# Projection and normalisation stage of a graph kernel: each step of a chunk one round later, weighing first in VectorE's round, and the bias as three bf16 rows in one matmul

### What is the reference?

```python
def _gat_layer(x, src, dst, ea, et, Ws, Wd, a_s, a_d, We, ae, te, Wo, bo, b, lg, lb):
    ...                                         # attention over the edges
    out = jax.ops.segment_sum(msg, dst, num_segments=N).reshape(N, D)
    out = out @ Wo + bo + b
    mu = out.mean(-1, keepdims=True)
    var = out.var(-1, keepdims=True)
    out = (out - mu) / jnp.sqrt(var + EPS_LN) * lg + lb
    return out + x

def _bn_relu(x, g, bvec, relu=True):
    mu = x.mean(0)
    var = x.var(0)
    x = (x - mu) / jnp.sqrt(var + EPS_BN) * g + bvec
    return jnp.maximum(x, 0.0) if relu else x
```

### Which lines change?

1. The rounds. DVE's round becomes weigh(c+1), stats(c-1), factors(c-2), finish(c-4): weighing comes first, and finish is one round later. ACT normalises tile n-15 and squares tile n-25 in the place of tile n. PE adds the sums of tile n-27. POOL and SP do shift_h(c-4) and load_h(c-4). Every loop gets one or two rounds more.
2. The bias. It is split into three bf16 rows (the sum rounded to bf16, the rounded rest, the rounded rest of that) on partitions 0, 32 and 64 of a zeroed tile of 65 partitions, and one bf16 matmul with 65 rows of ones adds them. Both bias vectors are therefore loaded three times, behind a memset, and DVE splits the sum in seven operations behind weigh(0).

```diff
+    SUMMED = 5 * CT + 2
...
-        bias = sb("bias", [1, 2, D])
+        bias = sb("bias", [65, 2, D])
+        bias16 = sb("bias16", [65, D], BF16)
+        ones16 = sb("ones16", [65, P], BF16)
...
-                sp.dma_start(bias[:, 0, :], w[f"bo{l}"].rearrange("(o n) -> o n", o=1)).then_inc(w_ready, 16)
-                sp.dma_start(bias[:, 1, :], w[f"b{l}"].rearrange("(o n) -> o n", o=1)).then_inc(w_ready, 16)
+                sp.wait_ge(bias_zeroed, 1)
+                for q in (0, 32, 64):
+                    sp.dma_start(bias[q:q + 1, 0, :], w[f"bo{l}"].rearrange("(o n) -> o n", o=1)).then_inc(w_ready, 16)
+                    sp.dma_start(bias[q:q + 1, 1, :], w[f"b{l}"].rearrange("(o n) -> o n", o=1)).then_inc(w_ready, 16)
...
+                def split_bias():
+
+                    dve.wait_ge(w_ready, 112)
+                    dve.wait_ge(bias_zeroed, 1)
+                    bi.link(v.tensor_tensor(bias[:, 0, :], bias[:, 0, :], bias[:, 1, :], ALU.add))
+                    bi.link(v.tensor_copy(bias16[:], bias[:, 0, :]))
+                    bi.link(v.tensor_tensor(bias[:, 1, :], bias[:, 0, :], bias16[:], ALU.subtract))
+                    bi.do(v.tensor_copy(bias16[32:64, :], bias[32:64, 1, :]))
+                    bi.link(v.tensor_copy(bias16[64:65, :], bias[64:65, 1, :]))
+                    bi.link(v.tensor_tensor(bias[64:65, 0, :], bias[64:65, 1, :], bias16[64:65, :], ALU.subtract))
+                    v.tensor_copy(bias16[64:65, :], bias[64:65, 0, :]).then_inc(bias_ready, 1)
+                v.memset(bias[:], 0.0).then_inc(bias_zeroed, 1)
+                bi.do(v.memset(ones16[:], 1.0))
                 weigh(0)
-                dve.wait_ge(w_ready, 48)
-                v.tensor_tensor(bias[:, 0, :], bias[:, 0, :], bias[:, 1, :], ALU.add).then_inc(bias_ready, 1)
-                weigh(1)
-                for c in range(1, NCK + 3):
+                split_bias()
+                for c in range(NCK + 4):
+                    if c + 1 < NCK:
+                        weigh(c + 1)
+                    if 0 <= c - 1 < NCK:
+                        stats(c - 1)
                     if 0 <= c - 2 < NCK:
                         factors(c - 2)
-                    if 0 <= c - 3 < NCK:
-                        finish(c - 3)
-                    if c - 1 < NCK:
-                        stats(c - 1)
-                    if c + 1 < NCK:
-                        weigh(c + 1)
+                    if 0 <= c - 4 < NCK:
+                        finish(c - 4)
...
-                    nc.tensor.matmul(psO[q][:], m.ones[0:1, :], bias[0:1, 0, :], start=True, stop=False)
+                    nc.tensor.matmul(psO[q][:], ones16[:], bias16[:], start=True, stop=False)
...
-                        if 0 <= n - 4 * CT < NT:
-                            sums(n - 4 * CT)
+                        if 0 <= n - SUMMED < NT:
+                            sums(n - SUMMED)
...
-                        if 0 <= n - 2 * CT < NT:
-                            normalise(n - 2 * CT)
                         if 0 <= n - 3 * CT < NT:
-                            square(n - 3 * CT)
+                            normalise(n - 3 * CT)
+                        if 0 <= n - 5 * CT < NT:
+                            square(n - 5 * CT)
```

More of the change, by code:

```diff
@@ L1467, in phase_project_norm @@
     par_ready = sem("rows_loaded")
+    bias_zeroed = sem("bias_zeroed")
+    bias_step = sem("bias_step")
     bias_ready = sem("bias_ready")
@@ L1540, in _ @@
                 load_h(1)
-                for c in range(2, NCK + 3):
+                for c in range(2, NCK + 4):
                     if c < NCK:
                         load_x(c)
-                    if 2 <= c - 3 < NCK:
-                        load_h(c - 3)
+                    if 2 <= c - 4 < NCK:
+                        load_h(c - 4)
             @block.gpsimd
@@ L1561, in _ @@
                 place_edges(pool, nc, m, d, placed, first, 2 * PLACED_PROJECT)
-                for c in range(2, NCK + 3):
+                for c in range(2, NCK + 4):
                     if c < NCK:
                         carried_rows(c)
-                    if 2 <= c - 3 < NCK:
-                        shift_h(c - 3)
+                    if 2 <= c - 4 < NCK:
+                        shift_h(c - 4)
                     if c < NCK:
@@ L1578, in _ @@
                 bch = Chain(dve, bn_step)
+                bi = Chain(dve, bias_step)
                 def weigh(c):
@@ L1670, in _ @@
                 pe.wait_ge(bias_ready, 1)
-                for c in range(NCK + 4):
+                for c in range(NCK + 6):
                     for t in range(CT):
@@ L1711, in _ @@
                 copy_turned(0)
-                for c in range(NCK + 3):
+                for c in range(NCK + 5):
                     for t in range(CT):
```

### What did one profiled run look like?

How to read it: one execution, slowest core, us unless ns; L and a number is a source line. 1 busy time by engine, 2 the same in 40 slices (tenths; PEclk the granted TensorE clock), 3 DMA queues, 4 the chain that set the end, 5 groups by cost and what they waited for, 6 DMA issues and landing times. The chain is left out here.

```text
span 7714.7 us, 103020 instructions
## 1 busy us (share of the span) xinstructions
PE 5501.5 (71%) x21382; PEld 3803.1 (49%) x21383; DVE 4562.5 (59%) x9626; ACT 1960.2 (25%) x6454; POOL 4805.4 (62%) x4886
## 2 busy tenths in 40 slices
PE   5768999977699999675677778995565554565550
PEld 2235565544566555454666664443444443444440
DVE  5357777777577777767344443223444456666667
ACT  0036666632366666332000001110000001000002
POOL 0017777765477777655777776777777733777750
PEclk8578999986889999866555557997777777777775
DMA  0075455522345545223111112433333323333322
GB/s 17 25 164 143 136 135 135 136 73 63 122 133 135 135 134 137 59 66 91 31 31 31 31 31 76 125 118 103 105 105 105 105 87 117 106 105 105 105 76 69
DMA packets 431408, 733.88 MB, mean 95 GB/s; under 512 B 112552, under 2 KB 278777, under 8 KB 429718
## 3 DMA queue, kind: packets, MB, share of 16 engines
q0 software_dynamic: 212352, 484.47, 24.0%
q1 hardware_dynamic: 217510, 246.12, 10.5%
q10 hardware_dynamic: 1348, 1.21, 0.0%
HBM read 610.03 MB, written 121.40 MB: 95 GB/s over the span
## 5 line engine op out<-in xcount | busy, mean ns | idle before, releaser
L746 POOL DMA_INDIRECT at_x<-table,at_idx x1664 | 1575.6, 947 | 587.8 <-issue 525.6
L821 PE MATMUL at_psO<-at_x,at_main 128*128 128x273 f32 x3328 | 1032.2, 434 | 157.3 <-DVE agg L1011 156.7
L1242 POOL DMA_INDIRECT order<-pay,pos x784 | 823.1, 1050 | 391.1 <-issue 245.0
L2789 PE MATMUL so_psO<-source_ring,so_hot 128*128 x1664 | 603.8, 540 | 489.2 <-issue 381.4
L2771 POOL DMA_INDIRECT source_ring<-gated_rows,so_idx x784 | 749.0, 955 | 286.5 <-issue 232.7
L2023 POOL DMA_INDIRECT conv_x<-conv_table,conv_idx x784 | 755.7, 964 | 263.7 <-issue 238.7
L2198 PE MATMUL rel_psO<-rel_ring,rel_hot 128*128 x1664 | 596.6, 536 | 449.4 <-issue 257.6
L2179 POOL DMA_INDIRECT rel_ring<-rel_table,rel_idx x784 | 741.3, 946 | 250.5 <-issue 237.9
L821 PEld LDWEIGHTS at_psO<-at_x,at_main 128*128 128x128 f32 x3328 | 606.3, 200 | 529.7 <-issue 412.1
L1011 DVE TENSOR_TENSOR agg<-agg,at_psO 128x273 f32 x1664 | 725.7, 436 | 221.6 <-DVE agg L1011 169.3
L2789 PEld LDWEIGHTS so_psO<-source_ring,so_hot 128*128 128x128 f32 x1664 | 458.9, 283 | 634.0 <-issue 531.4
(11 more groups left out here) (487 smaller groups left out, 8292.5 us busy)
## 6 DMA issues: line engine op xcount, KB each, us to landing
at_place<-places SPq DMA_DIRECT2D x208, 256.0 KB, 3.7
rel_table<-cr_rows SPq DMA_DIRECT2D x50, 1024.0 KB
at_x<-table,at_idx POOLq DMA_INDIRECT x1664
pj_x<-table SPq DMA_DIRECT2D x20, 640.0 KB, 4.2
order<-pay,pos POOLq DMA_INDIRECT x784, 2.1
conv_x<-conv_table,conv_idx POOLq DMA_INDIRECT x784, 2.4
rel_ring<-rel_table,rel_idx POOLq DMA_INDIRECT x784, 2.7
source_ring<-gated_rows,so_idx POOLq DMA_INDIRECT x784, 2.8
```

Source lines behind the costliest of these rows:

```text
L746: pool.indirect_dma_start(x[b][:, j, 0:TABW], None, d.table[0:NR, :], bass.IndirectOffsetOnAxis(ap=idx[b][:, j:j + 1], axis=0)).then_inc(x ...
L821: ins = nc.tensor.matmul(psO[j % BANKS][:, 0:AGG], main[b % 2][:, j, :], x[b][:, j, 0:AGG], start=True, stop=True)
L1242: pool.indirect_dma_start(d.order[0:TP * P, :], bass.IndirectOffsetOnAxis(ap=m.pos[:, t:t + 1], axis=0), m.pay[:, t, :], None).then_inc(pl ...
L2789: ins = nc.tensor.matmul(psO[j][:, 0:K], hot[b][:, j, :], x[:, bass.ds(ts[j] * K, K)], start=True, stop=True)
```

### How fast was the old version?

| what | us |
|---|---|
| median of 3 runs | 7712.72 (7710.42 to 7715.18) |
| the profiled execution, its own time | 7716.48 |
| its span in the trace | 7714.7 |
| the stage, layer 1, 1768.1 to 2002.5 of the span | 234.4 |
| the stage, layer 2, 3291.4 to 3525.2 of the span | 233.8 |
| busy in layer 1's stage: PE, DVE, ACT, POOL | 192.3, 153.4, 80.0, 118.6 |

### What was predicted before the run?

It took a closed DVE-PE-ACT-DVE loop of 20.65 us as the bound. Start, rounds, last tile and drain ended the stage 48.2 us sooner, 96.4 over two layers: 7616 us from 7712.7, range 7585 to 7655.

### Did it help?

Faster: a run takes 1.2% less time than it did.

The changed kernel takes 7617.27 us, median of 4 runs (7610.64 to 7622.94); beside it the kernel before took 7711.57 us (7707.02 to 7715.18, 4 runs). The ratio is 0.9878, 95% interval 0.9861 to 0.9895: faster by 94 us. The forecast was 7616. The profiled execution has a span of 7617.4 us.

A forecast was written before the change was run, and what follows sets the result against it.

The forecast's parts named there:

- The loop over the root: DVE's ten waits for ACT's square root, 56.3 us, would fall under 10 us per layer, only in the drain.
- one closed loop: DVE waits for PE and ACT, then PE for DVE: a single loop of 20.65 us makes the stage.
- The middle round: DVE's round once the loop is open: 11.5 us own work plus POOL holds of 2.6 and 2.35, 16.4 us.
- Start and early rounds: Layer 1 weighing ends: second at 1810.2, fifth at 1843.2, sixth at 1857.1, ninth at 1906.3.
- Last tile kept: From the ninth weighing's end to the last tile kept: 16.5 us, six cheaper bias products saving 2.8 from 19.3.
- The drain: From the last tile kept to the stage's end: unchanged at 31.2 us, with 27 and 36 as ends.
- A: POOL's two operations mostly miss DVE's two-input operations: middle rounds of 13.4 us instead of 16.4, 7590 us; chance 9%.
- B: Denser DVE work slows POOL's five indirect DMAs from 7.5 to 11.9 us, POOL becomes the bound: 7652 us; 11%.
- The sentence on the two rules: Whether two-input DVE operations block POOL's DMA descriptors (7652 us) or let them through (7616); no profile row separates them.
- C: PE's clock never rises from 0.50 and PE becomes the bound: 12.1 us gained per layer, 7688 us; chance 7%.
- D: PE's clock stays low and the bf16 bias matmul costs as much as the f32 pair: slower, 7764 us; 4%.
- E: Another wait, for turned tiles or sums, closes the loop at its old length: no gain, 7712 us; chance 3%.

The follow-up runs named there:

- e1: Kernel before with only the new bias, its rounds and order unchanged; 7698.12 us, ratio 0.9969 to the kernel before.
- e9: Kernel before with the new bias and POOL's carried-rows operation cut to one tile of five from the third chunk on; 7672.88 us, ratio 0.9941.
- e10: Kernel before, old bias, with POOL's carried-rows operation cut to one tile of five from the third chunk on; 7705.59 us, ratio 0.9985.
- e3: Changed kernel with every lag as before, keeping the new bias and DVE's weighing-first order; 7706.30 us, ratio 0.9981 to the kernel before.
- e5: Changed kernel with POOL's shift of h cut to one tile of five; 7587.01 us, ratio 0.9830 to the kernel before.
- e6: Changed kernel with POOL's shift of h and weighing of carried rows both given to DVE; 7577.50 us, ratio 0.9818 to the kernel before.
- e11: Changed kernel with the shift of h on DVE, carried rows on POOL for the first two chunks and DVE afterwards; 7563.77 us, ratio 0.9801.
- e2: Changed kernel with the old one-row f32 bias, all new rounds and order kept; 7664.75 us, ratio 0.9929 to the kernel before.

### Why was the prediction right, point by point?

- **The loop over the root, and that it goes.** Right: 56.3 us of waiting became none, less than the 10 allowed. But "one closed loop" was wrong. A second one through POOL, 20.65 us against 20.3, ruled the round (e1, e9, e10), and a third stood ready over ACT's squares, 18.7 us without the hold by POOL's carried rows and 20.6 with it (e3). The sentence that carried_rows fell largely into DVE's idle time was a misreading of the same kind: so it is in the round of the earlier trace rows, but in the rounds around it carried_rows holds the finish for 2.9 us (4.36 at 1873.40, 4.38 at 1914.72). The forecast survived because the change makes every lag longer as well; by the prediction's text alone, weighing first would have sufficed, and it does not.
- **The middle round, 16.4 us.** Measured 16.1. The terms: own work 11.5 (11.4 measured), the shift's hold 2.6 (2.58), the hold of carried_rows 2.35 (2.15). Charging carried_rows in full was right: its hold is there in e5 too, where the shift's is down to 0.41, and gone in e6.
- **Start and early rounds.** In the trace after, the stage begins 2.10 us earlier in the span (POOL's first operation at 1766.14 against 1768.24); with that added W(5) is at 1841.2 (1843.2 predicted), W(6) at 1857.3 (1857.1) and W(9) at 1905.7 (1906.3). Inside this two errors cancel: the first round with a finish took 16.1 and not 13.9, since both of POOL's operations hit at once, and W(2) came 2 us early. The 1.2 us for four more DMAs hardly came: POOL's second carried_rows, which waits for the parameter rows, started 0.2 us later. Splitting the bias took 4.7 us and not 2.6, because the last of its copies stood 2.41 us beside that same carried_rows; as predicted, this put off W(1) (by 2.2 us) and not W(2).
- **Last tile kept.** W(9) + 14.6 instead of + 16.5. The prediction gave the tiles only the bias's 0.47; a tile with sums took 2.06 us at full clock (1864.39 to 1866.45) instead of 2.77, that is 0.71 less: 0.50 from the bias, 0.09 from the turn, 0.11 from the product. The term was 2.8 us and should have been 4.7.
- **The drain, 31.2 us.** Measured 34.3 (1918.15 to 1952.48), 3.1 longer and inside the bound of 36. The part that was not seen is again the path through h:

```profile
1929.84 6.22 POOL L1562 TENSOR_TENSOR pj_h<-pj_h,pj_par 128x1280 f32<-128x1280 f32 x2 [7.54 <-DMA pj_h<-in_x]
```

```profile
1933.29 4.12 DVE L1623 TENSOR_TENSOR agg<-agg,pj_h 128x1280 f32<-128x1280 f32 x1 [2.88 <-POOL pj_h L1562]
```

  The load of h waits for the finish two chunks earlier, POOL's shift for the load, and DVE's last but one finish for the shift: 2.88 us of waiting and 2.6 of holding. In e11, without that shift, the same stretch is 32.4 us (1895.3 to 1927.7). The early W(9) and last tile (0.6 and 1.9 us) and the late drain (3.1) nearly cancel: the stage took 186.4 us against 186.2.
- **The time, and luck in it.** The sum is closer than its parts. Layer 2 gave 45.9 us and not 48.2, so the two stages gave 93.9 and not 96.4. The rest of the program, which is the same code, took 3.4 us less in this trace (spans less stages: 7246.5 before, 7243.1 after), within what it differs by from trace to trace. That 7617 stands beside 7616 is thus partly luck; beside the later runs the same kernel took 7628.07, a ratio of 0.9885.
- **PE.** "About 2.64 us a tile in tiles without sums, clock 0.50" was wrong in its clock: it rose within the first tiles (the product took 1.92 us at 1780.22 and 1.03 at 1783.85), and 1.20 us a tile was the rule. This only made PE's slack larger. Price of the bias step: 0.15 predicted, 0.12 measured. The clock does drop after a gap, as forecast: after 3.93 us of idle time the tile at 1903.64 took 4.1 us, and the next but one was at full clock.
- **The rivals.** A (POOL misses DVE) fell: two held operations in every middle round. B (indirect DMAs slowed by a denser DVE) fell: the five took 7.6 us of a round (1884.75 to 1892.33) against 7.4 before. The sentence on the two rules thus has its answer: the Trainium skill's page "SBUF — State Buffer", section "Who interferes with whom", infers that two-input operations of VectorE let GpSimd's descriptors through, and here only some of the DMAs grew from 0.96 to 1.2 us. The same page, section "SBUF: two separate sides", says that of a VectorE operation with two inputs in SBUF and a GpSimd operation that reads SBUF the first to start holds the shared ports for its whole instruction. The rows of the round above agree: both held operations started 0.55 to 0.59 us after POOL's and ended 1.35 us after its end. C (the clock never rises) fell by the tables by windows; D needed over 0.62 us for the new matmul at the lower clock, and it took 0.21 (1780.01 to 1780.22). E fell in the changed kernel, but it is what e3 does.
- **What each part is worth.** The prediction charged the bias at 2.8 us a layer in all and called PE's time in the stretch without sums free. In truth the changed kernel without the new bias is 0.4 to 0.5% slower (e2), some 34 to 39 us, because PE stays at 0.50 and becomes the bound. The forecast assumed the new price and so was not hurt, but its account of what the bias is for, 5.6 us in both layers, was too small by a factor of six or seven.

What stays open: why the clock does not rise in the tiles without sums when their bias matmul has a single row. PE is recorded as busy without a gap in that time (20.00 of 20 us in e2), so recorded idleness is not the reason. No run varied the number of rows between 1 and 65. No lag was changed alone. Nor was an extra buffer for h tried, which would take the load of h out of the second loop without cutting work.

### What carries over to other kernels?

When a loop over two engines is found, look for others of the same length before pricing its opening: here three passed through the same VectorE round (over the root, over the load of h with GpSimd, over ACT's squares), and each half of the change alone ended at 20.7 us again, each time with GpSimd's hold in it. The engine with the longest wait need not stand in the longest loop. An operation given to GpSimd to relieve VectorE is no relief where VectorE runs two-input operations without gaps: it cost 2.15 and 2.58 us of VectorE's time for work that VectorE does in 1.49, and taking it back gave 0.66% (both moved) to 0.84%. A round in which one engine's work happens to be missing, here the last one, shows how long the other loops are. Once the loops are open, a stage's round can be written as a sum of VectorE's rows, and four kernels came out within 0.1 us of it.

### What did the runs show of the hardware that I had not expected?

- A matmul over a single row is dearer than one over 65 rows of the same type and columns: 0.62 against 0.44 us per f32 pair at full clock, and it lengthens its neighbours (turn 0.31 against 0.22). The Trainium skill, page "TensorE: Matmul & The Clock Gate", section "Why this matters for your kernels", says that a single matmul over 32 rows takes as long as one over 128. No run here has 32 rows; for one row in f32 a like rule would not hold, as the two figures show.
- The granted clock stood at 0.50 for 80 to 105 us in the kernels with the one-row matmul, until the sums joined, with PE busy 20.00 of 20 us in nearly every window, and rose within about 4 us of PE's start in those with 65 rows, whether bf16 or f32, although these left PE idle for a quarter to a half of the time in the windows from 1778 to 1818.
- GpSimd's operation holds even a VectorE operation of 5 columns (0.17 us became 1.81), and one with a single tensor as its input (the TENSOR_SCALAR of the statistics, 0.17 us in most rounds, took 1.89 at 1920.43 of the changed kernel, until GpSimd's shift of h ended at 1922.30).
